# Where key and value projection units stand between the head pairs of a cross-attention loop

**Profile.** One profiled execution on the slowest core, in us unless ns is written; L12 is line 12 of the kernel. 1 busy time (PEld: TensorE's weight loads), 2 busy tenths in 40 slices (PEclk: granted clock), 3 DMA queues, 4 the chain that ended last, 5 costly groups with the idle time before them and its releaser, 6 DMA issues. The chain is left out here.

```text
span 870.8 us, 18429 instructions
## 1 busy us (share of the span) xinstructions
PE 762.7 (88%) x7387; PEld 632.6 (73%) x7387; DVE 511.3 (59%) x997; ACT 509.8 (59%) x852; POOL 222.4 (26%) x174
## 2 busy tenths in 40 slices
PE   4945889999998999999999999999999999857955
PEld 2533468787877888788778887888788788636743
DVE  3687465554655566555655665655566556745645
ACT  1704147666666667677766766676666676633323
POOL 1020250404041313122130404040404040153633
PEclk8965789999999999999999999999999999878968
DMA  7008866777777777767677778777777774650421
GB/s 208 1 0 250 201 143 176 165 190 153 188 168 178 154 189 187 163 179 154 177 158 188 167 187 167 185 171 188 150 188 167 191 146 108 160 138 2 122 71 43
DMA packets 59092, 133.28 MB, mean 153 GB/s; under 512 B 24640, under 2 KB 42280, under 8 KB 58920
## 3 DMA queue, kind: packets, MB, share of 16 engines
q1 hardware_dynamic: 54832, 123.39, 59.7%
q0 software_dynamic: 2048, 7.34, 3.1%
q10 hardware_dynamic: 2128, 1.38, 0.6%
HBM read 52.59 MB, written 5.57 MB: 67 GB/s over the span
## 5 line engine op out<-in xcount | busy, mean ns | idle before, releaser
L1331 ACT ACTIVATE probsT<-ps_T 125x448 f32<-125x448 f32 x376 | 191.1, 543 | 153.4 <-PE ps_T L1199 141.1
L1430 DVE CUSTOM_DVE_ANT_0 scores<-ps_scores,mask_sb 112x1500 f32<-112x1500 f32 x128 | 219.7, 1717 | 68.2 <-PE ps_scores L1177 51.6
L1199 PE MATMUL ps_T<-ident,scores 112*128 112x112 f32 (+1 forms) x1536 | 196.6, 264 | 27.6 <-ACT probsT L1331 25.4
L1199 PEld LDWEIGHTS ps_T<-ident,scores 112*128 112x128 f32 (+1 forms) x1536 | 171.3, 146 | 64.7 <-ACT probsT L1331 46.0
L1319 ACT ACTIVATE scores<-scores,shift 112x1500 f32<-112x1500 f32 x128 | 197.0, 1541 | 3.0 <-issue 2.1
L1158 PE MATMUL ps_proj<-room,wkvT 128*128 128x500 f32 x576 | 161.2, 417 | 12.5 <-DVE room L1533 8.4
L1096 POOL CAST room<-ctx_rows 128x1000 fp32r<-128x1000 f32 x45 | 47.4, 1053 | 446.0 <-PE ps_proj L1158 440.7
L1165 PE MATMUL ps_proj<-wkvT,room 128*125 128x256 f32 x1152 | 161.3, 290 | 0.0
L1165 PEld LDWEIGHTS ps_proj<-wkvT,room 128*125 128x125 f32 x1152 | 143.7, 188 | 7.1 <-issue 6.7
L1417 DVE SCALAR_TENSOR_TENSOR room<-ps_proj,xbk,room 128x500 fp32r<-128x500 f32 x96 | 70.7, 738 | 120.6 <-ACT room L1314 120.6
L1158 PEld LDWEIGHTS ps_proj<-room,wkvT 128*128 128x128 f32 x576 | 105.2, 196 | 35.0 <-issue 13.8
(11 more groups left out here) (257 smaller groups left out, 506.8 us busy)
## 6 DMA issues: line engine op xcount, KB each, us to landing
k_stack<-room SPq DMA_DIRECT2D x384, 187.5 KB, 3.7
ctx_rows<-in_ctx SPq DMA_DIRECT2D x48, 500.0 KB, 5.6
mask_sb<-in_mask_BxSxS_ff SPq DMA_DIRECT2D x32, 328.1 KB
q_stack<-q_hi SPq DMA_DIRECT2D x32, 112.0 KB, 5.4
q_hi<-k_stack SPq DMA_DIRECT2D x4, 448.0 KB, 3.8
q_lo<-k_stack SPq DMA_DIRECT2D x4, 448.0 KB, 4.0
q_stack<-q_lo SPq DMA_DIRECT2D x16, 112.0 KB, 5.5
x_sb<-in_x SPq DMA_DIRECT2D x1, 896.0 KB, 6.8
```

The lines of the kernel that those rows point to most:

```text
L1199: last = nc.tensor.transpose(ps_T[0:wide, (TB * t + k) % 2, j * PN:(j + 1) * PN], scores[:, t % 2, key:key + wide], keep["ident"][0:PN, 0:PN])
L1331: nc.scalar.activation(probsT[:, t % 2, k * TC:(k + 1) * TC], ps_T[0:LT, (TB * t + k) % 2, 0:TC * PN].rearrange("p (j n) -> p j n", j=TC), ...
L1430: nc.vector.tensor_tensor_reduce(out=split(scores[:, t % 2], NC), in0=ps_scores[0:PN, :, 0:LC], in1=split(mask_sb[:, a], NC), scale=-1.0, ...
```

**Old kernel.**

| | before |
|---|---|
| time, median of 3 runs | 866.38 us (865.82 to 866.56) |
| the profiled execution | 872.53 us, span 870.8 us |
| TensorE matmul busy | 762.7 us, 88% of the span |
| TensorE weight load busy | 632.6 us, 73% |
| VectorE busy | 511.3 us, 59% |
| ScalarE busy | 509.8 us, 59% |
| GpSimd busy | 222.4 us, 26% |
| mean granted TensorE clock | 0.934 of full speed |
| DMA | 133.28 MB, mean 153 GB/s |

**Task.**

```python
q = _w8a8_linear(x, wq, bq).reshape(B, N, H, D).transpose(0, 2, 1, 3)   # H = 16 heads, D = 16
k = (cond @ wk.T + bk).reshape(B, L, H, D).transpose(0, 2, 1, 3)        # L = 1500 keys
v = (cond @ wv.T + bv).reshape(B, L, H, D).transpose(0, 2, 1, 3)
scores = jnp.einsum('bhnd,bhld->bhnl', q, k) * inv_sqrt_d + mask[:, None]
attn = jax.nn.softmax(scores, axis=-1)
o = jnp.einsum('bhnl,bhld->bhnd', attn, v)
return _w8a8_linear(o, wo, bo)
```

**Modification.** The table of units gets another order. The second and third key unit of a half share slot 1 of their duo, the value units V3 and V4 each move one place forward, slot 1 of the third duo and slot 2 of the fourth are empty (but for the "R" unit). The number of units and what each computes stay. Order numbers, semaphore values and PSUM banks follow from the table. The first batch's units (`FIRST`) and those of the last (`UNITS_LAST`) are as before.

```diff
 UNITS = [
     ([("V", 0, 0)], [("V", 1, 0)], [("V", 2, 0)]),
-    ([("K", 0, 0)], [("K", 0, 1)], [("K", 0, 2)]),
-    ([("V", 3, 0)], [("V", 4, 0)], [("V", 5, 0)]),
-    ([("K", 1, 0)], [("K", 1, 1)], [("K", 1, 2)]),
+    ([("K", 0, 0)], [("K", 0, 1), ("K", 0, 2)], [("V", 3, 0)]),
+    ([("V", 4, 0)], [], [("V", 5, 0)]),
+    ([("K", 1, 0)], [("K", 1, 1), ("K", 1, 2)], []),
 ]
```

**Outcome.** New time over old: 0.9752, so faster.

| | before | after |
|---|---|---|
| time, median of 10 runs each, side by side | 867.32 us (863.41 to 873.92) | 845.88 us (843.69 to 851.19) |
| ratio after/before, 95% interval | | 0.9752 (0.9718 to 0.9787) |
| profiled execution | 872.53 us, span 870.8 | 850.02 us, span 848.2 |
| TensorE matmul busy | 762.7 us | 751.4 us |
| mean granted TensorE clock | 0.934 | 0.943 |

The account below looks back on a forecast made before the run. TensorE was taken to set the loop's pace, waiting on ScalarE, which key copies stop. 866.4 us less 21.6 of waits plus 7 of new waiting gives 852, rounded up to 853, between 846 and 862 in 8 of 10 cases.

Parts of the forecast that it names:

- the key stops bind: Batch loop: ScalarE stops 35.3 us in 16 stops for key copies, causing most of TensorE's 25.4 us PSUM-bank wait before transposes.
- the piece comes over a microsecond earlier: Third key unit of a half: its piece estimated 1.3 us earlier, the next half's first unit staying where it was.
- the stops shrink into TensorE's slack: ScalarE's key-copy stops: 2.2 us shrinks to about 0.9, inside about 1.07 us slack; those over 3 us keep something.
- 21.6 us off TensorE's waits: TensorE's waits before the transposes of the probabilities: 85% of 25.4 us taken off, 21.6 us.
- The second term: Next batch's transposes, after the last duo: 0.5 us new waiting for ScalarE per batch, 14 batches, 7 us added.
- The prediction's way to a slower kernel: Key copies bandwidth-limited, stops stay, empty slots cost about 0.5 us each in both short duos: about 872 us; slower 0.07.

**Why the prediction was right in its mechanism and wrong in its size.**

**The main cause.** For each half of the channels ScalarE writes three pieces of keys, and twelve DMAs then copy them away; it may write the other half's first piece only when those copies have landed. Before the change ScalarE stood still for that, 55.2 us over the kernel, and meanwhile did not empty a PSUM bank which TensorE needed for its transposes. Writing the third piece one slot earlier (a slot is a place for such units between two steps of the attention) gives the copies about 1.5 us more, and the stops nearly vanish: in the 460 us between 200 and 660, ScalarE's fell from 35.3 to 8.1 us and TensorE's waits from 17.9 to 4.1. That this is the whole gain was shown by two runs: with a third of the copies left out from the second batch on, the old order of units took 842.46 us and the new one 842.46 us as well, against 871.23 us for the kernel before. Only the interval counts, not the pairing: the same pairs one slot later gave 905.64 us.

**Which step held.** That the key stops bind, that the piece comes over a microsecond earlier while the other half's first unit stays, and that the stops shrink into TensorE's slack. The prediction put the third piece 1.3 us earlier; the trace gives 13.8 us until ScalarE goes idle in place of 12.28, so 1.5. It took 21.6 us off TensorE's waits. In the loop, from the first to the fifteenth output copy (one such copy ends each batch), those behind key stops fell from 22.0 to 2.4 us, 19.6 less. Of the 22.0 us, 19.2 lay in the seven batches without R units (short units of an earlier result, in every second batch), so the gain does too.

**Which step failed.** The prediction said 853 us (846 to 862); it measured 845.88, a hair outside. Its sum took 21.6 us off TensorE's waits and put 7 us of new waiting in. The second term was mis-sized: "0.5 us of new waiting per batch, 14 batches". In the trace the third transposes at the start of a batch wait 0.28 us in eight batches, and the kernel before waited 0.20 us at the same eight places; the new waiting is 0.08 us each, about 0.6 in all. With 0.6 in place of 7 the prediction's own sum gives 845.4. That this meets the measured time so closely is partly luck, because the sum also left out the two things that follow, and they work against each other.

**What the sum left out: the clock.** A stop costs TensorE more than its length when the clock falls after it. In the kernel before, the timeline around one stop shows it (TensorE alone):

```profile
193.82 1.60 PE L1158 MATMUL ps_proj<-room,wkvT 128*128 128x500 f32 x6
...
198.56 0.86 PE L1199 MATMUL ps_T<-ident,scores 112*128 112x112 f32 x4 [1.57 <-ACT probsT L1331]
199.10 2.85 PE L1158 MATMUL ps_proj<-room,wkvT 128*128 128x500 f32 x6
```

and the stretches of 1 us there, with the granted clock as the third number from the right:

```profile
197.00:198.00 1.00, 0.00 (x0) 0.00 (x0) 0.00 (x0) 0.60 (x2) 1.00 (x1) 1.00 0.81 264
198.00:199.00 1.00, 0.44 (x3) 0.44 (x4) 0.74 (x1) 0.94 (x3) 0.95 (x1) 0.90 1.06 250
199.00:200.00 1.00, 1.00 (x5) 0.91 (x4) 0.53 (x2) 0.54 (x2) 0.00 (x0) 0.50 0.90 146
```

After an idle time of 1.57 us the clock fell from 2.4 to 1.2 GHz (1.00 to 0.50) until about 202, and the six matmuls of a key unit took 2.85 us in place of 1.60. Two more stops of the kernel before, of 1.80 and 2.29 us, had such a fall behind them. The length of the stop alone does not decide it: this one was longer than the first, and the clock stayed at 1.00.

```profile
367.28 0.62 PE L1199 MATMUL ps_T<-ident,scores 112*128 112x112 f32 x4 [1.98 <-ACT probsT L1331]
```

```profile
368.00:369.00 1.00, 1.00 (x6) 0.74 (x4) 1.00 (x2) 1.00 (x2) 0.00 (x0) 1.00 0.93 145
```

What does decide it was not tried and stays open. The three batches with a fall took 42.5, 43.3 and 42.8 us where their like took 41.1 on average, 5.4 us in all: 4.4 of busy time and 1.0 of idle time. After the change none had a fall. (The Trainium skill, page "TensorE: Matmul & The Clock Gate", section "Part 1: The HAM clock gate", says that the array runs at half rate after idling and at the full 2.4 GHz after sustained work; the trace agrees on both levels.)

**The account of the two profiles.** The loop, from the first to the fifteenth output copy, went from 581.4 to 554.65 us, 26.8 less. Of these, 18.6 are TensorE's idle time (23.7 to 5.1), and 8.2 are busy time: 4.4 in the three batches with the slow clock, and 3.8 spread over the others (the rest of the subtraction, not explained by itself). The busy time too goes with the stops and not with the order of units: the old order with fewer copies has 548.5 us of it, the changed kernel 549.6, the kernel before 557.8. Outside the loop the last batch gave 4.6 back, the part before the first output copy 1.2, and the tail gained 1.7: 22.7 in all, and the spans differ by 22.6.

**What the last batch gave back.** Its units and instructions are the same, yet it took 44.6 us in the one profile of before and 46.6 to 49.2 in all the others. In the changed kernel TensorE, VectorE and ScalarE stand still together for about 14 us there, while GpSimd issues gathers:

```profile
738.00:743.00 5.00, 0.86 (x3) 0.23 (x2) 0.83 (x3) 0.15 (x2) 3.78 (x5) 0.82 0.69 181
743.00:748.00 5.00, 0.00 (x0) 0.00 (x0) 0.00 (x0) 0.00 (x0) 3.78 (x5) 0.50 0.66 182
```

The kernel before has smaller gaps in the same batch (8.6 us the longest on ScalarE). Why the engines stand still there, and whether the change makes it longer, was not tried and stays open.

**The rivals.** The prediction's way to a slower kernel was that the copies would finish no earlier, because bandwidth limits them. That was wrong: counted from the third piece, the twelve issues ended after 12.1 us before and after 11.4 us in the changed kernel. (Its 872 us for that case also does not follow from its terms: 0.5 us in each of two short duos over 14 batches is 14 us, which gives 880.) That the gain comes from fewer changes between kinds of matmuls on TensorE was a reading made after the result, from the mean time of a key unit (417 ns a matmul before, 409 after); with fewer copies both orders took the same time, though the key unit's mean still differs (413 and 408 ns), so it falls. Moving the value units into the free slots does nothing that can be measured either: with the key units paired and the values left where they were, 843.66 us beside 842.45 for the full change.

**What to carry to other kernels.**

When an engine off the bottleneck stops for a transfer, measure two intervals: the one at hand (here 12.28 us from the last piece written to where the engine goes idle) and the one needed (the same plus the stop, 14.65). Then look whether the last producer can stand earlier: here one slot was worth 2.5%. Before pricing a new wait, look whether the old kernel already has it: here 0.20 of the 0.28 us was there. To learn what an order of work is worth at most, shorten the transfer it waits for and run the old order: if that alone gives the gain, the order does nothing else. Such a kernel computes something else and is for measuring only. Price each stop of TensorE with the clock it may cost as well as its length, and read waits inside the loop apart from those behind it.

**What the runs showed of the hardware.**

- Idle times of 1.57, 1.80 and 2.29 us on TensorE were each followed by some 3 us at half clock; others of 1.98, 1.51 and 1.30 us in the same loop were not. In the kernel whose pairs stand one slot later, with stops of 2.6 to 3.7 us, every batch without R units had a clock of 0.92 to 0.96, and its loop grew by 29.3 us, 10.7 of them TensorE busy time on top of the idle time.
- Twelve DMAs of 187.5 KB took 10.64 us to issue on SyncE's queue, 0.89 us each, while such a DMA landed 3.7 us after its issue (the median over the kernel); eight took 6.75 us. In five of these microseconds, 418 to 423, the DMA share was 0.98 and the engines moved 213 GB/s. At that rate 187.5 KB take about 0.9 us as well (192,000 bytes / 213 GB/s, an estimate), so whether the queue or the transfers set that pace is not told apart. The Trainium skill, page "DMA: Bandwidth & Descriptors", section "Issuing engines are not separate DMA queues", calls the time to initiate a DMA "usually small relative to the DMA itself"; for one DMA the trace agrees (0.89 us beside 3.7), but in a row of twelve the issues add up to 10.64 us, the larger part of the wait.
